# Two attention and two mixture-of-experts layers on one core: hanging the norm and routing steps at other units

**Profiler page.** The page is one execution under the profiler, slowest core; times in us unless marked ns, Lnnn a source line. Parts: engine busy times, 40 slices in busy tenths (PEclk is TensorE's granted clock), DMA queues, the critical chain, the costliest instruction groups (busy, mean ns, idle before and its releaser), DMA issues.

```text
span 1388.2 us, 28098 instructions
## 1 busy us (share of the span) xinstructions
PE 1283.8 (92%) x11138; PEld 912.2 (66%) x11138; DVE 877.0 (63%) x2117; ACT 630.1 (45%) x1140; POOL 384.2 (28%) x351
## 2 busy tenths in 40 slices
PE   6988888798999999999998989898989997889997
PEld 4656666566777777767766666666666665557775
DVE  4588777677656665655556565747475757476664
ACT  4434334164555555565444444443444433345553
POOL 1111211165566656640000000000000000256664
PEclk9999999799999999999999999999999998999999
DMA  7000000100000000000221111111111111000000
GB/s 258 2 1 1 1 1 1 47 1 5 5 9 8 9 9 9 8 1 28 64 76 41 31 43 33 38 35 40 35 44 35 43 35 44 18 16 24 23 26 29
DMA packets 31146, 40.86 MB, mean 29 GB/s; under 512 B 4456, under 2 KB 26056, under 8 KB 30280
## 3 DMA queue, kind: packets, MB, share of 16 engines
q1 hardware_dynamic: 31016, 39.06, 9.8%
HBM read 34.81 MB, written 4.24 MB: 28 GB/s over the span
## 4 chain that ended last, share of the span: by engine, by line
PE 72%; DVE 15%; issue 7%; ACT 3%; DMA 2%; POOL 2%; SPq 0%; DVEq 0%; POOLq 0%; ACTq 0%
PE bank L745 13%; PE bank L747 12%; PE bank L746 12%; PE bank L1045 4%; PE bank L794 4%; PE bank L925 4%; PE bank L947 4%; PE bank L878 3%; PE bank L938 2%; PE bank L911 2%; PE bank L966 2%; DVE probs L1461 2%; DVE top L1543 1%; DVE probs L1336 1%; PE bank L1005 1%
## 5 line engine op out<-in xcount | busy, mean ns | idle before, releaser
L1669 POOL TENSOR_TENSOR h_lo<-y_or_h,h_hi 128x512 fp32r<-128x512 f32 x144 | 186.2, 1295 | 184.9 <-ACT h_hi L1113 184.9
L1191 ACT ACTIVATE fs<-bank 128x512 f32<-128x512 f32 x208 | 124.5, 599 | 239.5 <-PE bank L747 238.8
L1423 DVE TENSOR_TENSOR ft<-fs,bank 128x512 f32<-128x512 f32 x192 | 131.4, 684 | 158.5 <-PE bank L747 156.9
L747 PE MATMUL bank<-x_hi_r,w_lo 128*128 128x512 f32 x480 | 190.0, 396 | 0.0
L1216 ACT ACTIVATE fs<-bank 128x512 f32<-128x512 f32 x128 | 76.8, 600 | 172.3 <-PE bank L747 172.2
L1461 DVE TENSOR_TENSOR probs<-bank,cst 128x512 f32<-128x512 f32 x128 | 82.1, 683 | 79.0 <-PE bank L925 79.0
L1663 POOL TENSOR_TENSOR x_lo<-XT,x_hi_r 128x512 fp32r<-128x512 f32 x24 | 30.8, 1283 | 343.4 <-ACT x_hi_r L1103 343.4
L1336 DVE TENSOR_TENSOR probs<-bank,cst 128x512 f32<-128x512 f32 x128 | 85.0, 686 | 63.4 <-PE bank L794 62.1
L747 PEld LDWEIGHTS bank<-x_hi_r,w_lo 128*128 128x128 f32 x480 | 90.4, 188 | 21.4
L1669 POOL TENSOR_TENSOR h_lo<-probs,h_hi 128x512 fp32r<-128x512 f32 x64 | 83.0, 1297 | 62.5 <-ACT h_hi L1113 62.3
L1113 ACT ACTIVATE h_hi<-y_or_h 128x512 fp32r<-128x512 f32 x144 | 89.7, 623 | 10.4 <-DVE y_or_h L1397 9.3
(11 more groups left out here) (241 smaller groups left out, 2909.4 us busy)
## 6 DMA issues: line engine op xcount, KB each, us to landing
arena<-den_rows SPq DMA_DIRECT2D x32, 256.0 KB, 5.2
w_ffn<-den_rows SPq DMA_DIRECT2D x32, 256.0 KB, 5.5
sq<-rstd_list SPq DMA_DIRECT2D x22, 256.0 KB, 3.1
w_ffn<-in_w SPq DMA_DIRECT2D x1, 3264.0 KB, 21.3
den_rows<-rden SPq DMA_DIRECT2D x32, 64.0 KB, 1.5
out<-XT SPq DMA_DIRECT2D x8, 256.0 KB, 2.1
XT<-in_x SPq DMA_DIRECT2D x1, 1792.0 KB, 9.2
w_ffn<-in_w SPq DMA_DIRECT2D x1, 1728.0 KB, 12.4
```

What stands on the lines that cost most here:

```text
L747: return pe.matmul(out_, w_rest, x, start=False, stop=stop)
L1191: act.activation(fs[:, s % 2, :], bank[s % 2][:, :], ACT.Silu).then_inc(f_s[i], 1)
L1423: dve.tensor_tensor(dst, fs[:, s % 2, :], bank[2 + s % 2][:, :], ALU.mult).then_inc(f_t[i], 1)
L1669: pool.tensor_tensor(h_lo[:, s % 3, :], fh[s % 3], h_hi[:, s % 3, :].bitcast(F32), ALU.subtract).then_inc(f_hl[i], 1)
```

**Starting point.**

| | before |
|---|---|
| median of three runs | 1394.29 us (1391.2 to 1396.59) |
| profiled execution | 1390.04 us |
| its span | 1388.2 us, granted TensorE clock 0.976 |
| TensorE (PE) busy | 1283.8 us (92%) |
| VectorE (DVE) busy | 877.0 us (63%) |
| ScalarE (ACT) busy | 630.1 us (45%) |
| GpSimd (POOL) busy | 384.2 us (28%) |
| chain that ended last | PE 72%, DVE 15%, issue 7%, ACT 3%, DMA 2%, POOL 2% |

**Computes.**

```python
# layer 0: lightning attention, 16 heads of 8, chunks of 128 tokens
q, k, v = silu(x @ Wq), silu(x @ Wk), silu(x @ Wv)
scores = einsum('bhid,bhjd->bhij', qi, ki) * mask           # per chunk
o = scores @ vi + lam_q * (qi @ kv);  kv = lam_c * kv + (ki * lam_k).T @ vi
o = layernorm(o) * gamma + beta
x = layernorm(x + (o * sigmoid(x @ Wg1 @ Wg2)) @ Wo)
# layer 1: 32 experts; 2 of 4 groups are kept, then the top 8 experts
w = normalised top-8 weights of sigmoid(x @ gate_w.T)
x = layernorm(x + sum_e w_e * (silu(x Wg_e) * (x Wu_e)) Wd_e + shared(x))
# layer 2: causal linear attention, 16 heads of 64
q, k = elu(x @ Wq) + 1, elu(x @ Wk) + 1;  v = x @ Wv
S += k v^T;  z += k;  y = (q S) / (q z + eps)
x = layernorm(x + y @ Wo)
# layer 3: 16 experts, 2 of 4 groups, then the top 4 experts
x = layernorm(x + (x + routed(x) + shared(x)))
```

**Change tried.** The steps of the tails hang at other units in `TAIL0_AT`, `TAIL2_AT` and the three tables for the joints. In the first group, the gate's product comes after the scores of chunk 0 in place of before them, and the eight widening copies of the queries are made by ScalarE (planes 0 to 3) and VectorE (planes 4 to 7), each put between the products of q, k and kv. No computation is added or left out.

```diff
--- before.py
+++ after.py
@@ -84,7 +84,8 @@
     return order
 
 
-FIRST0 = [("q", 0, 0), ("k", 0, 0), ("kv", 0, 0), ("kv", 1, 0), ("gate", 0, 0)] + scores0(0, 0, 1, 2, 3)
+FIRST0 = [("q", 0, 0), ("k", 0, 0), ("kv", 0, 0), ("kv", 1, 0)] + scores0(0, 0, 1, 2, 3) + [("gate", 0, 0)]
+FIRST_WIDEN = {("k", 0): (0,), ("kv", 0): (1,), ("kv", 1): (2, 3)}
 LOOP0 = loop0()
 LAST0 = [u for u in LOOP0 if u[0] in ("pv", "upd") or u[0] == "sc" and u[1] < NC]
 UNITS0 = LOOP0
@@ -136,35 +137,35 @@
 
 
 TAIL0_AT = (
-    ("o", ("upd", 3, 0), 0),
-    ("amean", ("sc", 1, 1), 1), ("ac", ("sc", 1, 1), 1), ("asq", ("sc", 1, 1), 1), ("avar", ("upd", 0, 0), 1),
-    ("ave", ("q", 0, 0), 1), ("apow", ("q", 0, 0), 1), ("abc", ("sc", 2, 0), 1), ("an", ("sc", 2, 1), 1),
-    ("agb", ("sc", 2, 1), 1), ("aog", ("sc", 2, 2), 1), ("ax", ("sc", 2, 3), 1), ("awo", ("upd", 1, 0), 1),
-    ("r", ("upd", 1, 0), 1), ("sq", ("upd", 1, 0), 1), ("var", ("pv", 2, 0), 1), ("ve", ("sc", 3, 2), 1),
-    ("pow", ("sc", 3, 2), 1), ("bc", ("kv", 0, 0), 1), ("xo", ("sc", 4, 0), 1), ("logit", ("upd", 3, 0), 1),
-    ("sig", ("upd", 3, 0), 1),
-    (0, ("sc", 1, 1), 2), (1, ("sc", 1, 2), 2), (2, ("q", 0, 0), 2), (3, ("sc", 2, 0), 2), (4, ("sc", 2, 3), 2),
-    (5, ("upd", 1, 0), 2), (6, ("sc", 3, 1), 2), (7, ("sc", 3, 3), 2), (8, ("kv", 0, 0), 2),
-    ("cwT", ("sc", 4, 1), 2), ("cw", ("sc", 4, 1), 2),
+    ("o", ("kv", 1, 0), 0), ("amean", ("pv", 0, 0), 1), ("ac", ("pv", 0, 0), 1), ("asq", ("sc", 1, 3), 1),
+    ("avar", ("sc", 1, 3), 1), ("ave", ("sc", 1, 3), 1), ("apow", ("sc", 1, 3), 1), ("abc", ("sc", 2, 1), 1),
+    ("an", ("sc", 2, 1), 1), ("agb", ("sc", 2, 1), 1), ("aog", ("sc", 2, 2), 1), ("ax", ("sc", 2, 2), 1),
+    ("awo", ("sc", 3, 1), 1), ("r", ("sc", 3, 1), 1), ("sq", ("sc", 3, 1), 1), ("var", ("sc", 3, 3), 1),
+    ("ve", ("sc", 3, 3), 1), ("pow", ("gate", 0, 0), 1), ("bc", ("pv", 3, 0), 1), ("xo", ("sc", 4, 2), 1),
+    ("logit", ("sc", 4, 3), 1), ("sig", ("kv", 1, 0), 1), (0, ("sc", 1, 0), 2), (1, ("pv", 0, 0), 2),
+    (2, ("sc", 1, 2), 2), (3, ("q", 0, 0), 2), (4, ("q", 0, 0), 2), (5, ("sc", 2, 0), 2), (6, ("sc", 3, 0), 2),
+    (7, ("sc", 3, 1), 2), (8, ("sc", 3, 3), 2), ("cwT", ("sc", 4, 0), 2), ("cw", ("sc", 4, 1), 2),
 )
 
 
 TAIL0_END = (
-    ("amean", 7, 1), ("ac", 7, 1), ("asq", 7, 1), (0, 6, 3), ("avar", 7, 6), (1, 6, 6), ("ave", 7, 7), ("apow", 7, 7),
-    (2, 6, 9), ("abc", 7, 11), ("an", 7, 12), ("agb", 7, 12), (3, 6, 13), ("aog", 7, 14), ("ax", 7, 15), (4, 6, 16),
-    ("awo", 7, 17), ("r", 7, 18), ("sq", 7, 18), (5, 6, 19), ("var", 7, 22), (6, 6, 22), ("ve", 7, 23), ("pow", 7, 23),
-    (7, 6, 25), ("bc", 7, 28), ("xo", 7, 29), (8, 6, 30), ("cwT", 6, 35), ("cw", 6, 35), ("logit", 7, 37),
-    ("sig", 7, 37), (0, 7, 40), (1, 7, 43), (2, 7, 46), (3, 7, 48), (4, 7, 50), (5, 7, 52), (6, 7, 54), (7, 7, 57),
-    (8, 7, 60), ("cwT", 7, 65), ("cw", 7, 65),
+    ("amean", 7, 0), ("ac", 7, 0), ("asq", 7, 0), (0, 6, 1), ("avar", 7, 3), (1, 6, 4), ("ave", 7, 3),
+    ("apow", 7, 4), (2, 6, 5), ("abc", 7, 6), ("an", 7, 8), ("agb", 7, 8), (3, 6, 5), ("aog", 7, 10),
+    ("ax", 7, 11), (4, 6, 9), ("awo", 7, 14), ("r", 7, 14), ("sq", 7, 18), (5, 6, 9), ("var", 7, 20),
+    (6, 6, 14), ("ve", 7, 20), ("pow", 7, 21), (7, 6, 19), ("bc", 7, 29), ("xo", 7, 29), (8, 6, 21),
+    ("cwT", 6, 31), ("cw", 6, 32), ("logit", 7, 32), ("sig", 7, 32), (0, 7, 32), (1, 7, 42), (2, 7, 42),
+    (3, 7, 42), (4, 7, 47), (5, 7, 48), (6, 7, 52), (7, 7, 54), (8, 7, 57), ("cwT", 7, 62), ("cw", 7, 66),
 )
 
 
-TAIL1_END = (("h1", 0), ("d0", 1), ("h2", 1), ("d1", 2), ("d2", 4), ("r", 6), ("sq", 6), ("var", 9), ("ve", 9),
-             ("pow", 9), ("rt", 12), ("xo", 23))
+TAIL1_END = (
+    ("h1", 0), ("d0", 4), ("h2", 6), ("d1", 8), ("d2", 10), ("r", 11), ("sq", 19), ("var", 22), ("ve", 22),
+    ("pow", 25), ("rt", 32), ("xo", 42),
+)
 TAIL2_END = (
-    (("y0", 11), ("y1", 11), ("wo0", 12), ("wo1", 13), ("wo2", 14), ("wo3", 15), ("r", 17), ("sq", 17), ("var", 19),
-     ("ve", 19), ("pow", 19), ("bc", 23), ("xo", 23), ("logit", 26), ("sig", 26), (0, 27), (1, 29), (2, 31), (3, 33),
-     (4, 34), (5, 35)),
+    (("y0", 13), ("y1", 13), ("wo0", 15), ("wo1", 15), ("wo2", 17), ("wo3", 17), ("r", 17), ("sq", 18),
+     ("var", 18), ("ve", 18), ("pow", 19), ("bc", 21), ("xo", 22), ("logit", 22), ("sig", 24), (0, 24),
+     (1, 27), (2, 28), (3, 29), (4, 32), (5, 34)),
     ((6, 1), (7, 3), (8, 4), ("cwT", 8), ("cw", 8)),
 )
 
@@ -225,12 +226,12 @@
 
 
 TAIL2_AT = (
-    ("y0", ("num", 0, 1)), ("y1", ("num", 0, 2)), ("wo0", ("U", 0, 0)), ("wo1", ("U", 0, 1)), ("wo2", ("kv", 2, 1)),
-    ("wo3", ("kv", 2, 3)), ("r", ("kT", 2, 0)), ("sq", ("kT", 2, 1)), ("var", ("num", 1, 1)), ("ve", ("num", 1, 1)),
-    ("pow", ("num", 1, 1)), ("rt", ("num", 1, 3)), ("xo", ("kT", 3, 1)),
-    ("logit", ("num", 2, 1)), ("sig", ("num", 2, 1)), (0, ("num", 2, 2)), (1, ("num", 2, 3)), (2, ("den", 2, 0)),
-    (3, ("U", 2, 0)), (4, ("U", 2, 1)), (5, ("num", 3, 0)), (6, ("num", 3, 1)), (7, ("num", 3, 2)),
-    (8, ("num", 3, 3)), ("cwT", ("U", 3, 0)), ("cw", ("U", 3, 1)),
+    ("y0", ("num", 0, 0)), ("y1", ("den", 0, 0)), ("wo0", ("kv", 2, 0)), ("wo1", ("kv", 2, 0)),
+    ("wo2", ("kv", 2, 0)), ("wo3", ("kv", 2, 2)), ("r", ("kv", 2, 3)), ("sq", ("kT", 2, 0)),
+    ("var", ("sc", 2, 0)), ("ve", ("sc", 2, 1)), ("pow", ("num", 1, 2)), ("rt", ("num", 1, 2)),
+    ("xo", ("kv", 3, 0)), ("logit", ("kv", 3, 2)), ("sig", ("kv", 3, 2)), (0, ("kT", 3, 0)),
+    (1, ("num", 2, 0)), (2, ("sc", 3, 0)), (3, ("num", 2, 1)), (4, ("sc", 3, 3)), (5, ("num", 3, 0)),
+    (6, ("num", 3, 0)), (7, ("num", 3, 0)), (8, ("num", 3, 0)), ("cwT", ("num", 3, 3)), ("cw", ("U", 3, 0)),
 )
 
 
@@ -1117,9 +1118,10 @@
 
             def widen(g, k):
 
-                if k == 0:
-                    if g == 0:
-                        act.wait_ge(head_step, 3)
+                if g == 0:
+                    act.wait_ge(head_step, 3)
+                    act.wait_ge(a_prod, 1)
+                elif k == 0:
                     act.wait_ge(a_prod, 4 * g + 1)
                     if g >= 2:
                         act.wait_ge(a_filled, job0("sc", g - 2, NC - 1, ORDER0[3]) + 1)
@@ -1152,9 +1154,8 @@
                 if g == 0:
                     for early in FIRST0:
                         unit0("first", 0, early)
-                        if early[0] == "gate":
-                            for k in range(8):
-                                widen(0, k)
+                        for k in FIRST_WIDEN.get(early[:2], ()):
+                            widen(0, k)
                 for u, unit in enumerate(list0(g)):
                     if g == NG - 1 and u == LAST0.index(("sc", 3, ORDER0[2])):
                         split_x(0, g, 1)
@@ -1365,8 +1366,13 @@
                                       ALU.mult).then_inc(head_step, 1)
                     dve.wait_ge(head_step, 2)
                     dve.tensor_tensor(halves, halves, other, ALU.add).then_inc(head_step, 1)
-                    for step, half in (("q", 0), ("k", 0), ("kv", 0), ("kv", 1)):
+                    dve.wait_ge(head_step, 3)
+                    for k, (step, half) in enumerate((("q", 0), ("k", 0), ("kv", 0), ("kv", 1))):
                         product0(step, 0, half)
+                        if k == 0:
+                            dve.wait_ge(a_prod, 1)
+                        dve.tensor_scalar(qbd[0][:, :, 4 + k, :], qT, head8[:, 4 + k:5 + k], None,
+                                          ALU.mult).then_inc(a_qbd, 1)
                     dve.wait_ge(d_w0, 16)
                     centre(w0[:, 3:4, :], 1, 0)
                     for early in FIRST0:
```

**Estimate beforehand.** TensorE, busy 1283.8 of 1388.2 us, was taken to set the time. 11 + 11 + 3.5 - 4 - 4 is 17.5 us, so 1394.3 becomes about 1377 us, range 1361 to 1394 us.

**After the run.** The edit saved 4.8% of the run time.

The kernel takes 1324.84 us in the median (1323.47 to 1325.63), against 1395.44 us for the kernel before; the ratio is 0.952 with a 95% interval of 0.949 to 0.955. One execution of the kernel before took 1761.94 us; it is among its median's four runs but not in the ratio.

A forecast was written before the change was run, and what follows sets the result against it.

The forecast's parts named there:

- The first norm's root: Stage 0: TensorE's 15.7 us wait for the first norm's reciprocal root, in seven groups; 11 us expected back.
- The routing weights' transposition: Mostly stage 2: moved to seven units behind the last routing step, its 15.2 us wait should nearly go, 11 us.
- The start: At the start, scores wait 5.8 us for ScalarE's widening copies; with half on VectorE, about 3.5 us come back.
- The charge for VectorE in stage 0: Stage 0: routing steps 3 to 5 now come before the products of q and k; 4 us more charged.
- The charge for the division in stage 2: Stage 2: last chunk's division comes two units earlier while its denominators still travel; 4 us charged.
- only its 104 us of idle time can be won: Whole span: TensorE's work is left alone, so only its 104 us of idle time can be gained.
- the joints give nothing: The joints' changed tables were given no gain in the forecast sum.

**Why the prediction was wrong.**

**The main cause.** TensorE, which sets the time, waited for results of VectorE, and for a root on GpSimd that needs one of them. They stood late in VectorE's queue, behind other steps of the tails, while ready work of TensorE stood behind the product that waited. The new places took most of these waits away: TensorE's idle time fell by 51.6 of 104.4 us, by 22.5 us in stage 0 and 22.7 us in stage 2. Each stage's loop table does this by itself. With the new table of stage 0 alone the kernel took 1362.6 us against 1394.0, with that of stage 2 alone 1365.3 us. The other 13.3 us between the two profiles are TensorE's busy time, for the same matmuls at a granted clock of 0.988 in place of 0.976. The direction was forecast; the size, 17.5 us where some 70 came, was not. For the loop of stage 0 the sum held 11 - 4 = 7 us, and its table alone gave 31.4; for the loop of stage 2 it held 11 - 4 = 7 us, and that table alone gave 28.7.

**The first norm's root: right mechanism, sized at 11 us, larger.** The forecast was that an earlier addition on VectorE, and one more pair of scores on TensorE ahead of the product that spreads the root over the features, take most of a 15.7 us wait away. With only that front of the first norm moved, the wait fell to 1.2 us and the kernel took 1372.9 us against 1394.0, 21.1 us less. So this term was 10 us short. It took the wait for the whole of the gain; in the profiles 6.2 us came from the stage's matmuls, which ran faster.

**The routing weights' transposition: right, sized at 11 us.** With it alone one step later in stage 2, the kernel took 1384.4 us against 1394.5, 10.1 us less.

**The start: right for the first scores, 3.5 us forecast.** They wait 1.95 us for the widening copies in place of 5.8. But the gate's product now lies between the first scores and the first values, and those start at 21.8 us against 22.7 in the kernel before, and 23.2 to 24.9 in six other kernels with the old start. So 0.9 to 3.1 us are left, and no run has the new start alone.

**The charge for VectorE in stage 0: the wrong sign.** This is the first step that failed: "the routing steps 3 to 5 now come before the products of q and k ... I charge 4 us more". In fact the scores' wait for those products fell from 11.2 to 4.9 us, 1.95 of which are at the start. On VectorE's timeline only steps 4 and 5 passed these products; step 3 stood ahead of them before too. The steps that came earlier fell into time in which VectorE had nothing to do. In the kernel before, in the group whose spreading product waited for the root, VectorE stood idle for 2.57 us while TensorE waited, because the next scores to mask came only behind it; after the change routing steps 3 to 5 run there, from 110.52 to 112.08 us, between two masks. VectorE's busy time between 60 and 220 us rose from 123.6 to 143.6 us while TensorE's rose from 139.1 to 154.8. What took the scores' wait away is mostly one step: with the residual's product ahead of those scores, on top of the moved front of the first norm, it fell from 12.5 to 4.8 us. With the whole table of stage 0, the earlier routing steps included, it was 3.0 us, so these added nothing to it. But the kernel with the residual's product moved was not faster (1372.4 us against 1372.9), as TensorE then waited 4.0 us for the gated output. Only the whole table, with the later steps moved too, takes the kernel on to 1362.6 us; which of them give these last 10 us stays open.

**The charge for the division in stage 2: right, though its place was read wrongly.** The prediction held that "the division of the last chunk comes two units earlier, while its denominators still travel" would cost 4 us. In the table its first half comes three units earlier and its second half four units later. VectorE's waits for the denominators' rows rose from 11.0 to 35.9 us in stage 2, at the first half. With division, output products and norm moved and the routing left, TensorE had new waits of 5.4 us ahead of scores whose masks stood behind that division, stage 2 was 4.1 us longer, and the kernel took 1396.8 us against 1394.0 (ratio 1.000 to 1.005). After the whole change these waits are 5.5 us and so are still paid, within the gain.

**What the sum left out.** This is the second failed step, and in stage 2 the larger: the sum took two waits of TensorE on VectorE for untouched. They are 6.9 us for the denominators' bank and 6.7 us for the state's. Both come from routing steps ahead of the read that empties the bank, and both went with the routing steps. They stayed when the output half of the table moved without the routing (6.9 and 6.1 us) and when the transposition alone moved (6.9 and 6.6 us); so the routing's place, and not the transposition's or the output's alone, is their cause, though the routing was moved only together with the output half. The sum also held the busy time of TensorE fixed ("only its 104 us of idle time can be won"), which left out 13.3 us. That the joints give nothing is neither confirmed nor refuted: no run has their tables alone.

The Trainium skill's page "PSUM — Partial Sum Buffer", section "Engine vs sequencer instructions", states that VectorE's queue is strict FIFO; the trace of the kernel before agrees, as the denominators, complete at 736.31 us, were read only at 739.51, right behind routing step 2, whose last operation ran at 739.30. The Trainium skill's page "Perfetto Trace Analysis", section "Optimization Strategy", says to find the gaps on the limiting engine and to make their dependencies start sooner or complete faster. The trace agrees for the root, which ended 2.8 us after the variance in place of 4.2. The 1.13 us of scores that TensorE did in the meantime filled the rest of that gap.

**What to carry to other kernels.**

When the places of small steps in several in-order queues change together, take each wait of the limiting engine that ends on a queue the change reorders, and ask what stands ahead of the releasing instruction in that queue; a wait may go although its releaser was not moved. An engine that is busy for 63% is not a price for work put earlier: look whether the earlier place is one where it stands idle, as VectorE did behind the wait that the same change took away. A step that waits for a transfer is a price all the same, since everything behind it in the queue waits with it: the division moved ahead of its rows cost TensorE 5.5 us. Taking one wait away alone can move the loss to the next step, so hooks that follow each other have to be moved, and tested, as a set.

**What the runs showed of the hardware.**

TensorE's busy time is not a constant of the work: the same 11138 matmuls took 1283.8 us before and 1270.5 us after. In the four stretches of 40 us from 60 to 220 us the granted clock was 0.95, 0.96, 1.00 and 0.95 before, and 1.00 in all four after. Before, 1305 recorded matmuls took 139.1 us there, and after, 1509 took 154.8 us. In the terms of its two levels, part of those stretches ran at 1.2 GHz before and all of them at 2.4 GHz after. The Trainium skill's page "TensorE: Matmul & The Clock Gate", section "What's actually happening", puts it so: "the default state is throttled, and activity releases the throttle." The trace agrees in direction: with fewer idle gaps the granted clock went from 0.976 to 0.988 over the span.

What a fall costs is seen in the kernel before. After a wait of 1.84 us the spreading product at 99.88 us took 2.08 us, where one of the same shape at 120.40 took 1.16; the granted clock from 100 to 102 us was 0.50, the lower level. Not every wait had this price, as the product at 120.40 came after one of 2.15 us. The clock also differs between executions of one kernel: with the new table of stage 0 alone three took 1362.5 to 1363.3 us at a mean granted clock of 0.979 to 0.980, and one 1353.55 us at 0.988. So a saving of some us can be a matter of the clock, and no run here tells how much of the rise after the change comes from the shorter gaps.

A wait for which the profile names no releaser ("issue") can be followed by its times. The five ahead of the scores of stage 2 after the change, 5.5 us in all, end when a mask behind a division is through that had waited 4.5 to 7.65 us for its rows. The one of 6.0 us ahead of the last chunk's numerators in the kernel before ends at 1172.07 us, 0.1 us after VectorE's last addition to the state (1171.53 + 0.44 us), which stood behind routing steps; after the change it is 3.4 us.
